# Leaving out the unread constant products of turns 1 to 8 in an eigenvector kernel

**Profiler page.** How to read it: one execution, slowest core, us unless ns; L and a number is a source line. 1 busy time by engine, 2 the same in 40 slices (tenths; PEclk the granted TensorE clock), 3 DMA queues, 4 the chain that set the end, 5 groups by cost and what they waited for, 6 DMA issues and landing times.

```text
span 450.8 us, 8856 instructions; the slowest of 8 cores (437.3 to 450.8 us)
## 1 busy us (share of the span) xinstructions
PE 395.8 (88%) x2274; PEld 307.9 (68%) x2274; DVE 323.9 (72%) x1411; ACT 282.5 (63%) x980; POOL 173.7 (39%) x634
## 2 busy tenths in 40 slices
PE   1799999999999998879889899898799989989994
PEld 1597867767777776657655666665577867857993
DVE  4756649899889887897478688878845755634555
ACT  1744547777777785763677777776534552466674
POOL 0235536667666665553255455545410000001110
PEclk9998569999999999985699999999969999999998
DMA  6990000000000000000000000000000000000001
GB/s 181 281 243 2 1 2 0 3 1 2 2 2 2 1 3 1 2 2 2 1 1 2 2 2 1 2 2 2 2 2 0 2 1 1 1 0 0 1 2 47
DMA packets 6915, 9.07 MB, mean 20 GB/s; under 512 B 672, under 2 KB 3664, under 8 KB 6864
## 3 DMA queue, kind: packets, MB, share of 16 engines
q1 hardware_dynamic: 6626, 8.35, 6.6%
q10 hardware_dynamic: 238, 0.16, 0.3%
HBM read 7.93 MB, written 0.52 MB: 19 GB/s over the span
## 4 chain that ended last, share of the span: by engine, by line
PE 54%; ACT 15%; DVE 11%; POOL 9%; issue 8%; DMA 1%; POOLq 0%; ACTq 0%; DVEq 0%
PE bank L1106 5%; PE bank L543 3%; PE bank L670 3%; PE bank L1114 2%; PE bank L701 2%; PE bank L660 2%; PE bank L899 2%; PE bank L702 2%; ACT ht L1263 2%; PE bank L553 2%; PE bank L677 2%; PE bank L588 2%; ACT ms L1263 2%; PE bank L599 2%; PE bank L626 2%
## 5 line engine op out<-in xcount | busy, mean ns | idle before, releaser
L660 PEld LDWEIGHTS bank<-hv,reflectors 1*128 1x128 f32 x124 | 19.2, 193 | 34.6 <-issue 18.8
L1754 POOL COPY hid_t<-feat_t 128x128 f32<-128x128 f32 (+1 forms) x10 | 4.3, 464 | 94.3 <-DVE feat_t L2344 94.3
L670 PE MATMUL bank<-a_sb,pair 128*128 128x161 f32 (+62 forms) x126 | 30.6, 327 | 7.2 <-ACT a_sb L1395 7.0
L543 PE MATMUL bank<-at,w_t 128*128 128x512 f32 x64 | 33.7, 609 | 0.0
L701 PE MATMUL bank<-h_rows_sb 1*128 1x127 f32 (+62 forms) x126 | 28.8, 310 | 3.3 <-DVE h_rows_sb L2035 2.7
L1659 POOL TENSOR_TENSOR hv<-reflectors,hv 1x1 f32<-1x1 f32 x63 | 11.3, 180 | 52.8 <-DVE hv L2058 51.0
L670 PEld LDWEIGHTS bank<-a_sb,pair 128*128 128x128 f32 x126 | 21.9, 213 | 13.0 <-ACT pair L1382 7.2
L1593 ACT ACTIVATE hid_t<-bank,gate_b 128x128 f32<-128x128 f32 (+3 forms) x72 | 26.2, 424 | 6.9 <-PE bank L1114 4.0
L677 PE MATMUL bank<-a_sb,con 128*128 128x161 f32 (+62 forms) x126 | 27.2, 300 | 0.8 <-ACT xs L1392 0.8
L1648 POOL TENSOR_SCALAR hv<-hv,reflectors 1x1 f32<-1x1 f32 x63 | 16.6, 264 | 27.4 <-DVE reflectors L2028 23.3
L660 PE MATMUL bank<-hv,reflectors 1*128 1x1 f32 x124 | 24.4, 264 | 3.0 <-DVE reflectors L2028 3.0
(11 more groups left out here) (413 smaller groups left out, 1252.6 us busy)
## 6 DMA issues: line engine op xcount, KB each, us to landing
out<-x SPq DMA_DIRECT2D x2, 256.0 KB, 2.3
con<-in_constants SPq DMA_DIRECT2D x1, 483.5 KB, 4.0
w_nat<-in_L_gnn_W SPq DMA_DIRECT2D x2, 128.0 KB, 6.8
e_int<-in_L_gnn_src ACTq DMA_DIRECT2D x1, 128.0 KB
l_w<-in_L_gnn_W SPq DMA_DIRECT2D x2, 64.0 KB
wg<-in_L_gnn_Wg SPq DMA_DIRECT2D x2, 64.0 KB
adj_n<-in_adj SPq DMA_DIRECT2D x1, 64.0 KB, 4.1
x<-in_x SPq DMA_DIRECT2D x4, 0.5 KB, 11.0
```

The costliest lines, as they stand in the source:

```text
L543: mm(l0_mid[k][:, :], w_t[:, WB_W1 + k, :], at[n % 2][:, :, :], start=True, stop=True).then_inc(s["l0_hid"], 1)
L660: mm(h_ct, raw(h), before(h, FACTOR), start=True, stop=True).then_inc(s["h_ct"], 1)
L670: mm(bank[5][:, k:n], pair[:, h:h + 2 * P - 1:2], a_sb[:, k:n], start=True, stop=True).then_inc(s["h_rows"], 1)
```

**Old kernel.**

| what | value |
|---|---|
| time, median of 3 runs | 452.7 us (448.96 to 453.0) |
| profiled execution, its own time | 452.58 us |
| its span, slowest core (core 3) | 450.8 us, mean granted clock 0.942 |
| spans of the 8 cores | 437.3 to 450.8 us |
| TensorE busy (core 3) | 395.8 us, 88% |
| VectorE, ScalarE, GpSimd busy (core 3) | 323.9, 282.5, 173.7 us |
| chain that ended last: TensorE, ScalarE, VectorE, GpSimd, issue | 54%, 15%, 11%, 9%, 8% |
| records of `kept_warm`'s matmul (line 588, core 3) | 68, from 61.2 to 334.6 us |

**Task.**

```python
    L = jnp.diag(deg) - A
    L_norm = d_inv_sqrt[:, None] * L * d_inv_sqrt[None, :]
    _, U = jnp.linalg.eigh(L_norm)
    agg = jnp.einsum('mn,bnd->bmd', U.T, features)
    h = jax.nn.relu(agg @ W1 + b1)
    out = h @ W2 + b2
    return jnp.einsum('nm,bmd->bnd', U, out)
```

**Modification.**

`kept_warm` returns at once, without its wait and its product, when its argument is under `B_FIRST`, which is 9. The 256-column calls of turns 1 to 8 go (argument `i`), and the 128-column calls of turns 1 to 7 (argument `i + 1`); the 128-column call of turn 8 has the argument 9 and stays, as do all later ones. That is 15 of 34 calls.

```diff
             def kept_warm(turns, cols):
 
+                if turns < B_FIRST:
+                    return
                 pe.wait_ge(s["j_v1_sb"], turns)
                 mm(bank[1][:, 0:cols], ident, con[:, 0:cols], start=True, stop=True)
```

**Outcome.** The edit cost 1.0% of the run time.

| what | before | after |
|---|---|---|
| median of all 20 runs each | 450.92 us (444.56 to 456.77) | 453.68 us (449.87 to 476.66) |
| ratio after / before | | 1.0101, 95% interval 1.0071 to 1.013 |
| median span over all cores, undisturbed runs | 439.9 us (18 of 25 runs, taken with the experiments below) | 444.8 us (16 of these 20) |
| profiled run: spans of the 8 cores | 437.3 to 450.8 us | 437.8 to 450.1 us |

The kernel became 1.0% slower, about 4.5 us. The time was lost on most cores, not on one: the middle core is 4.9 us longer.

A forecast was written before the change was run, and what follows sets the result against it. TensorE was taken as nearly always busy in turns 1 to 8, row products waiting for ScalarE's copy. 8 x 0.09 + 7 x 0.10 = 1.4 us at most, 1 us taken (0.2%): 452 us, between 447.5 and 458.5.

The forecast's parts named there:

- The gain: Turns 1 to 8: row products start 0.09 and 0.10 us earlier without the constant products; 1.4 us at most, 1 us taken.
- The mis-sized term: Start of a row product after its ScalarE copy ends: about 0.05 us, taken from a square's wait in the same trace.
- The clock: Less TensorE work in turns 1 to 7 could lower the granted clock; possible, not likely; slower by over 1%: 0.25.
- 5.4 us in 6 or more: Turns 1 to 7: work left after the removal was said to keep TensorE this busy, making clock dips unlikely.
- Its price: Clock dips of about 1.5 us each, possibly in every turn; seven dips would make it about 462 us.
- The bounds of the time: Whole kernel: between 447.5 and 458.5 us around a predicted 452 us; within 1% given 0.63.

**Why the prediction was wrong.**

**The main cause.** The kernel became 1.0% slower because TensorE's clock fell to half in turns that had kept it before. The eight unread 256-column products, one right behind the transpose of each of turns 1 to 8, were the work that had kept it up. Without them six of eight cores fell to 0.50 of the full clock once in turns 2 to 6, each beginning 2.5 to 2.7 us after a transpose, and such a turn (counted from one transpose to the next) took 25.0 us (four cores) or about 19 us (two) instead of 17.3 to 17.4; before the change no core did. With the wide products alone put back, no core fell and the time was that of before (ratio 0.9992, 0.9946 to 1.0039). With the narrow ones (128 columns, later in the turn) alone put back the loss stayed whole (1.0127, 1.0085 to 1.017). With one column in place of 256 and 128, at the same places and behind the same waits, seven of eight cores fell: it is the columns, not the waits or the order. With all of them out and one 256-column product put some 1.5 us later into each of these turns, no core fell. That the place counts, and not the larger number of columns alone, is argued from where the falls begin; 256 columns far from the transpose were not tried.

**The gain: a step that failed by its size.** The forecast took about 1 us of gain, from row products that would start 0.09 and 0.10 us earlier once the constant products no longer stood ahead of them. It measured 0: turns at the full clock were 17.6, 17.8 and 17.4 us long with and without them. The mis-sized term was the delay from the end of a ScalarE copy to the product that waits for it. The forecast took 0.05 us, from another wait of the same turn. In this place the trace after shows 0.15 us with nothing in between, and with the wide product in between it had been 0.14; at the narrow product's place it is 0.15 in both. So the constant products had not held the row products back at all. Why this delay is longer than at the other wait was not tried.

**The clock: named, but held for unlikely.** The forecast told this path as the way to a slower time and set it aside because the work left would keep TensorE busy for "5.4 us in 6 or more". That step failed, first by its figure: 5.42 us is the least that core 0 of the kernel before shows for any 6 us of turns 2 to 6 (taken every 0.5 us), with the products still in. With them out, there are stretches of 5.13 us. It failed, second, as a sign: with one 256-column product moved 1.5 us later there are such stretches too, and no core fell. The same view of busy time by stretch, core 0: before, changed, and with the product moved.

```profile
117.00:123.00 6.00, 5.42 (x35) 4.11 (x36) 5.22 (x23) 4.64 (x18) 4.07 (x14) 1.00 0.01 2
```

```profile
90.00:96.00 6.00, 5.13 (x30) 3.62 (x29) 5.26 (x26) 4.37 (x16) 3.99 (x16) 1.00 0.00 0
```

```profile
115.50:121.50 6.00, 5.13 (x33) 3.90 (x34) 5.22 (x23) 4.65 (x18) 4.07 (x14) 1.00 0.00 2
```

The busy share also counts a product of a single column like one that streams 128: both stand in the timeline of before with 0.38 to 0.39 us. What the falls followed was one place: in the 2.46 us behind the transpose TensorE was busy for 1.73 us instead of 2.03, while a whole turn at the full clock still had 16.03 of 17.38 us, against 16.39 before.

**Its price was off in both directions.** The forecast had dips of 1.5 us in each of seven turns for this case, 462 us in all. In turns 2 to 6 there was one fall on each of six cores, but four of them cost about 7.7 us (25.0 against 17.3 to 17.4): once fallen, the clock stayed at half for 17 us. The two short ones cost 1.6 us, close to the 1.5 us that was named. The mean core lost 4.2 us in turns 2 to 6 this way, and the middle core's span over all undisturbed runs grew by 4.9 us.

**What held.** The bounds of the time held the result (453.68 us), but on the other side of the baseline than the forecast said. That was largely luck: the expected mechanism gave nothing, and the other one, at the price named for it, would have passed the upper bound. A fall that the kernel before already had at the start of turn 8 on core 0, and on which the forecast based its price, did not grow there: from the transpose of turn 7 to that of turn 8 core 0 took 20.5 us in both kernels. Another core now took 27.5 us there, but by a fall that began 2.7 us behind its transpose, like the others.

The Trainium skill, in "TensorE: Matmul & The Clock Gate", Part 1, section "What's actually happening", says that "the default state is throttled, and activity releases the throttle". The kernel with one column in each of these products agrees as far as it goes: the same instructions with less for the array to do, and seven of eight cores lost the full clock.

**What to carry to other kernels.**

A product whose result nobody reads is not free to remove where TensorE works in short dependent pieces: look for what it does to the granted clock in the thinnest stretch of a turn, not to the busy share of the turn. Before counting on a gain from taking work off a queue, see whether the instruction behind it was waiting for something else anyway; here the row product started 0.47 us after the wide product that stood before it, but it was waiting for a copy, and the removal gained nothing. When such products are to be pruned, try the kinds apart: leaving out the narrow ones here cost and gained nothing that showed (0.9992), the wide ones were worth 1%.

**What the runs showed that was not expected.**

- The lengths of falls differ. In the changed kernel the clock stayed at half from about 110.7 to 127.7 us on core 0, while the busy view gave TensorE 1.00 of every whole microsecond from 111 to 127; two other cores were back within 4 us. With narrow products or single columns all falls of turns 2 to 6 but one (a turn of 22.1 us) cost 1.3 to 1.6 us. What sets the length was not tried and stays open, as does why a core falls in one turn and not in the next, which has the same instructions.
- By microseconds the granted clock is 1.00 or 0.50; values between (0.83, 0.63) stand only where it changes. The Trainium skill, in "TensorE: Matmul & The Clock Gate", Part 1, section "What's actually happening", names two rates, 1.2 and 2.4 GHz. The trace agrees as far as it goes: it gives shares of the full speed, and its lower level is half of the upper.
- Eight cores do the same work, but fall in different turns (4 or 5 in the changed kernel, 2 to 6 in all): a single core's trace would mostly have shown one fall or none. Counting cores over the whole chip settled what the time with one column in each product (ratio 0.9996 to 1.0114) could not.
